# Attention of two sequences: a loop of two passes becomes one pipeline of 16 turns

## The edit

The loop is gone: the program is written out once, with 16 turns in a row (turns 0 to 7 for sequence 1, 8 to 15 for sequence 2). Load, layer norm and transposes of sequence 2 are done within turn 6, its latents, keys and values within turn 7, as jobs that share the one PSUM bank that queries and row maxima used already. Sequence 2 has its own keys and values; to find room for them the ring of the first exponential goes from 8 to 4 buffers (the other half holds x of sequence 2), and the folded weights lie where keys and values of sequence 2 come later, so they are copied to HBM in turns 0 to 3 and read back from there.

```diff
+PR_RING = 4
+TURNS = B * PAIRS
+TOKEN_JOBS = [(20, "turn", 0, 0), (37, "turn", 0, 1), (49, "turn", 1, 0), (57, "turn", 1, 1),
+              (61, "turn", 2, 0), (69, "turn", 2, 1), (73, "turn", 3, 0), (77, "turn", 3, 1)]
+LATENT_JOBS = [(20, "lat", 0, 0), (37, "lat", 1, 0), (49, "lat", 2, 0), (57, "lat", 3, 0),
+               (61, "value", 0, 0), (69, "value", 1, 0), (73, "value", 2, 0), (77, "value", 3, 0)]
+MOMENTS_AT = {6: 0, 24: 1, 52: 2, 64: 3}
+RSTD_AT = {8: 0, 26: 1, 54: 2, 66: 3}
+NORM_AT = {14: 0, 32: 1, 58: 2, 70: 3}
...
+    if p == PAIRS - 2:
+        jobs = jobs + TOKEN_JOBS
+    if p == PAIRS - 1:
+        jobs = jobs + LATENT_JOBS
...
-        pr = sb("pr", [P, RING, BLK])
+        both = sb("pr", [P, KT * D])
+        pr = both[:, 0:PR_RING * BLK].rearrange("p (r n) -> p r n", n=BLK)
+        x_next = both[:, PR_RING * BLK:].rearrange("p (t d) -> p t d", d=D)
...
-                        if not (first and s < RING):
-                            wait_lo(act, p, s - RING)
-                        act.activation(pr[:, s % RING, 0:w], src, ACT.Exp).then_inc(S["probs"], 1)
+                        if not (first and s < PR_RING):
+                            wait_lo(act, p, s - PR_RING)
+                        act.activation(pr[:, s % PR_RING, 0:w], src, ACT.Exp).then_inc(S["probs"], 1)
...
+                        if p == PAIRS - 2 and s in RSTD_AT:
+                            rstd_next(RSTD_AT[s])
+                        if p == PAIRS - 2 and s == 0:
+                            pool.wait_ge(S["staged"], 2 * DMA * PAIRS)
+                            pool.wait_ge(S["kept"], DMA * KEPT)
+                            pool.wait_ge(S["lo_pool"], POOL_LOS * p + los_before(1, False))
+                            fill(1)
...
+                        if p == PAIRS - 2 and s in MOMENTS_AT:
+                            moments_next(MOMENTS_AT[s])
+                        if p == PAIRS - 2 and s in NORM_AT:
+                            norm_next(NORM_AT[s])
...
-            with nc.Fori(0, B) as b:
-                nc.disable_value_cache = True
-                build_attention(nc, A, w["x"][b], y_dram[b], recip_rows, zero_rows, x_slots)
-                nc.disable_value_cache = False
+            build_attention(nc, A, w["x"], y_dram, recip_rows, zero_rows, x_slots, m_kept, n_kept)
```

More of the change, by code:

```diff
@@ L186, with turn_jobs @@
 FIRST_SPLITS = 7
+FIRST_JOBS = QB + FIRST_ROWS
+def turn_jobs(p):
+    jobs = [j for j in BANK_JOBS if p < TURNS - 1 or j[2] < 2]
+    if p == PAIRS - 2:
+        jobs = jobs + TOKEN_JOBS
+    if p == PAIRS - 1:
+        jobs = jobs + LATENT_JOBS
+    return sorted(jobs)
+JOBS = [turn_jobs(p) for p in range(TURNS)]
+JOBS_BEFORE = [FIRST_JOBS + sum(len(j) for j in JOBS[:p]) for p in range(TURNS)]
 ON_DVE = [s % STEPS in (10, 20, 30) for s in range(2 * STEPS)]
@@ L277, in build_attention @@
         lat = rec[:, :, :].rearrange("p q n -> p (q n)")
-        x = pr[:, :, :].rearrange("p r (t d) -> p (r t) d", d=D)
+        x = both[:, :].rearrange("p (t d) -> p t d", d=D)
+        x_next = both[:, PR_RING * BLK:].rearrange("p (t d) -> p t d", d=D)
+        lat_next = both[0:LD, PR_RING * BLK:]
         st, mv, rs, ve = (y[:, i, 0:KT * n].rearrange("p (t n) -> p t n", n=n)
                           for i, n in enumerate((6, 2, 1, 1)))
-        x_v = x_seq.rearrange("(t p) d -> p t d", p=P)
-        ps, xh, xl, kh, kl, va, vc = (T[k] for k in ("ps", "xt_hi", "xt_lo", "k_hi", "k_lo", "v_hi", "v_lo"))
+        st_next, mv_next = sb("st_next", [P, 2, 6]), sb("mv_next", [P, TPB, 2])
+        x_v = [x_in[b].rearrange("(t p) d -> p t d", p=P) for b in range(B)]
+        ps, xh, xl, khs, kls, vas, vcs = (T[k] for k in ("ps", "xt_hi", "xt_lo", "k_hi", "k_lo", "v_hi", "v_lo"))
+        kh, kl, va, vc = khs[0], kls[0], vas[0], vcs[0]
         SCORE_BANK, MAX_BANK, Y_BANK, BANK = 0, 3, 5, 7
@@ L303, in first_max_steps, with jobs_at, jobs_to @@
             return steps[:TPB], steps[TPB:]
-        def jobs_at(s, last):
-            kept = [j for j in BANK_JOBS if not (last and j[2] == 2)]
-            return [(n, j) for n, j in enumerate(kept) if j[0] == s]
+        def jobs_at(s, p):
+            return [(JOBS_BEFORE[p] + n, j) for n, j in enumerate(JOBS[p]) if j[0] == s]
+        def jobs_to(p, *job):
+            at = [n for n, j in enumerate(JOBS[p]) if j[1:] == job]
+            return JOBS_BEFORE[p] + at[0] + 1
         def splits_at(s, last):
@@ L312, in splits_at, with rows_to @@
             return [(n, j) for n, j in enumerate(kept) if j[0] == s]
[L314 to L324, removed]
+        def rows_to(p, head, qb):
+            if any(j[1:] == ("row", head, qb) for j in JOBS[p]):
+                return jobs_to(p, "row", head, qb)
+            return jobs_to(p - 1, "row", head + 2, qb) if p else first_row_job(qb) + 1
+        NSPLITS = len(SPLITS)
         def turns(eng, turn):
-            for p in range(PAIRS):
-                turn(p, p == 0, p == PAIRS - 1)
+            for p in range(TURNS):
+                turn(p, p == 0, p == TURNS - 1)
         def block_jobs(job, s, after, p, first):
@@ L345, in late_jobs @@
                     if STEPS * half + block_end(qb) + after >= 2 * STEPS:
-                        job(PAIRS - 1, half, qb)
+                        job(TURNS - 1, half, qb)
         def split_waits(p, head, qb, first):
-            jobs = [n for n, j in enumerate(BANK_JOBS) if j[1:] == ("proj", 2, qb)]
-            read = FIRST_JOBS + NJOBS * p + jobs[0] + 1
             if head == 1:
-                return (project_job(QB - 1) + 1, None) if first else (FIRST_JOBS + NJOBS * (p - 1) + jobs[0] + 1, 2 * STEPS * p)
-            return read, 2 * STEPS * p + STEPS * (head - 2) + block_end(qb) + 1
+                return (project_job(QB - 1) + 1, None) if first else (jobs_to(p - 1, "proj", 2, qb), 2 * STEPS * p)
+            return jobs_to(p, "proj", 2, qb), 2 * STEPS * p + STEPS * (head - 2) + block_end(qb) + 1
         def wait_lo(eng, p, s):
@@ L380, in stage, with keep, bring_back, load_next @@
                         sp.wait_ge(S["bank_made"], projected)
-                    sp.dma_start(f32(stage_hi[:, :, :]), f32(T["m_hi"][:, pair, :, :])).then_inc(S["staged"], DMA)
-                    sp.dma_start(f32(stage_lo[:, :, :]), f32(T["m_lo"][:, pair, :, :])).then_inc(S["staged"], DMA)
+                    if pair == PAIRS:
+                        sp.wait_ge(S["kept"], DMA * KEPT)
+                    for k, (to, name) in enumerate(((stage_hi, "m_hi"), (stage_lo, "m_lo"))):
+                        src = f32(T[name][:, pair, :, :]) if pair < PAIRS else m_kept[k, pair - PAIRS].rearrange("p (t c) -> p t c", t=DT)
+                        sp.dma_start(f32(to[:, :, :]), src).then_inc(S["staged"], DMA)
+                def keep(n):
+                    pair, k = n // 2 % PAIRS, n % 2
+                    if n < 2 * PAIRS:
+                        src = f32(T[("m_hi", "m_lo")[k]][:, pair, :, :])
+                        sp.dma_start(m_kept[k, pair].rearrange("p (t c) -> p t c", t=DT), src).then_inc(S["kept"], DMA)
+                    else:
+                        src = f32(T[("n_hi", "n_lo")[k]][:, pair, :])
+                        sp.dma_start(n_kept[k, pair], src).then_inc(S["kept"], DMA)
+                def bring_back(n):
+                    if n == 0:
+                        sp.wait_ge(S["latent_used"], 2 * STEPS * PAIRS)
+                    sp.dma_start(f32(T["nn"][:, n % 2, n // 2, :]), n_kept[n % 2, n // 2]).then_inc(S["n_back"], DMA)
+                def load_next(g):
+                    if g < 2:
+                        sp.wait_ge(S["turned"], QB)
+                    else:
+                        sp.wait_ge(S["bank_made"], jobs_to(PAIRS - 2, "turn", g - 2, 1))
+                    sp.dma_start(x_next[:, TPB * (g % 2):TPB * (g % 2 + 1), :],
+                                 x_v[1][:, TPB * g:TPB * (g + 1), :]).then_inc(S[f"loaded{g}"], DMA)
                 def divide(p, half, qb):
@@ L414, in turn @@
                             if more and (half, qb) == (0, 2):
-                                stage(p + 2, FIRST_JOBS + NJOBS * p + 8)
+                                stage(p + 2, jobs_to(p, "proj", 2, 3))
+                            n = 4 * p + 2 * half + qb // 2
+                            if qb % 2 == 0 and n < 16 * B:
+                                clear_slots(n)
+                            if qb % 2 and n < KEPT // 2:
+                                keep(2 * n)
+                                keep(2 * n + 1)
+                            if qb % 2 and 0 <= n - 4 * (PAIRS + 1) < 2 * PAIRS:
+                                bring_back(n - 4 * (PAIRS + 1))
+                            if (p, half, qb) == (PAIRS - 3, 1, 0):
+                                load_next(0)
+                            if (p, half, qb) == (PAIRS - 3, 1, 2):
+                                load_next(1)
+                            if (p, half, qb) == (PAIRS - 2, 0, 3):
```

(159 more changed lines are left out.)

26 lines of the change are left out of this document (12 added, 14 removed).

## What the kernel has to compute

```python
# B, L, D, H, HD, LD = 2, 2048, 256, 16, 64, 64
x = layernorm(x)
q = einsum("bld,dhk->blhk", x, Wq)
latent = einsum("bld,dc->blc", x, Wkv_down)
k = einsum("blc,chk->blhk", latent, Wk_up)
v = einsum("blc,chk->blhk", latent, Wv_up)
attn = softmax(where(causal, einsum("bqhd,bkhd->bhqk", q, k) / sqrt(HD), min))
y = einsum("bhqk,bkhd->bqhd", attn, v)
out = einsum("bqhd,hdo->bqo", y, Wout)
```

## Baseline

| what | value |
| --- | --- |
| median of 3 runs | 2909.42 us |
| the profiled execution | 2912.84 us |
| its span | 2911.1 us |
| mean granted TensorE clock | 0.952 |
| busy share of the span: TensorE, VectorE, ScalarE, GpSimd | 92%, 67%, 59%, 67% |

### Profiler output for the unedited kernel

The page is one execution under the profiler, slowest core; times in us unless marked ns, Lnnn a source line. Parts: engine busy times, 40 slices in busy tenths (PEclk is TensorE's granted clock), DMA queues, the critical chain, the costliest instruction groups (busy, mean ns, idle before and its releaser), DMA issues. The chain is left out here.

```text
span 2911.1 us, 47628 instructions
## 1 busy us (share of the span) xinstructions
PE 2691.3 (92%) x13656; PEld 2235.4 (77%) x13656; DVE 1954.0 (67%) x4383; ACT 1722.0 (59%) x4016; POOL 1942.0 (67%) x1739
## 2 busy tenths in 40 slices
PE   5899999999999589999999999969998999979995
PEld 4588888888888458888888888868886887768884
DVE  3777877777785377877787777535564455664466
ACT  2477777777778347777777777833323443224442
POOL 2598988998999459898899899942262321463235
PEclk9799999999999779999999999989998999879997
DMA  3011111111111101111111111144342443223553
GB/s 74 14 36 31 36 36 32 36 36 38 30 32 39 47 14 36 32 35 36 39 28 36 39 28 32 39 147 139 111 142 98 142 149 95 80 102 127 178 174 116
DMA packets 158331, 197.14 MB, mean 68 GB/s; under 512 B 57964, under 2 KB 122482, under 8 KB 157048
## 3 DMA queue, kind: packets, MB, share of 16 engines
q1 hardware_dynamic: 144760, 160.17, 18.8%
q0 software_dynamic: 12288, 33.57, 3.6%
q10 hardware_dynamic: 1024, 0.26, 0.0%
HBM read 119.95 MB, written 88.65 MB: 72 GB/s over the span
## 5 line engine op out<-in xcount | busy, mean ns | idle before, releaser
L372 POOL TENSOR_TENSOR pl<-pr,ph 128x512 fp32r<-128x512 f32 (+3 forms) x1184 | 1376.4, 1186 | 184.4 <-ACT ph L626 164.0
L623 ACT ACTIVATE pr<-ps 128x512 f32<-128x512 f32 (+3 forms) x1280 | 690.3, 539 | 401.9 <-DVE ps L751 187.6
L800 DVE TENSOR_REDUCE part<-ps 128x1 f32<-128x512 f32 (+3 forms) x1152 | 703.3, 617 | 128.7 <-PE ps L460 112.8
L626 ACT ACTIVATE ph<-ps 128x512 fp32r<-128x512 f32 (+3 forms) x1280 | 689.3, 539 | 0.0
L460 PE MATMUL ps<-k_hi,q_parts 128*128 128x512 f32 (+3 forms) x1280 | 497.1, 391 | 36.9 <-DVE part L800 32.4
L474 PE MATMUL ps<-q_parts,k_hi 128*128 128x512 f32 (+3 forms) x1280 | 483.6, 378 | 0.3
L494 PE MATMUL ps<-ph,v_hi 128*128 128x512 f32 (+3 forms) x1280 | 471.6, 368 | 2.2 <-POOL pl L372 1.8
L475 PE MATMUL ps<-q_row,k_lo 65*128 65x512 f32 (+3 forms) x1280 | 472.3, 369 | 0.0
L495 PE MATMUL ps<-ph,v_lo 128*128 128x512 f32 (+3 forms) x1280 | 468.4, 366 | 0.0
L496 PE MATMUL ps<-pl,v_hi 128*128 128x512 f32 (+3 forms) x1280 | 465.6, 364 | 0.0
L460 PEld LDWEIGHTS ps<-k_hi,q_parts 128*128 128x128 f32 x1280 | 246.0, 193 | 137.9 <-DVE part L800 60.1
(11 more groups left out here) (215 smaller groups left out, 3876.8 us busy)
## 6 DMA issues: line engine op xcount, KB each, us to landing
x_slots<-zero_rows SPq DMA_DIRECT2D x64, 296.0 KB, 4.0
work<-x_slots SPq DMA_DIRECT2D x148, 128.0 KB, 2.5
e_slots<-work SPq DMA_DIRECT2D x148, 128.0 KB, 1.7
rec<-recip_rows SPq DMA_DIRECT2D x128, 128.0 KB, 3.5
y_latent<-y_sums SPq DMA_DIRECT2D x128, 128.0 KB, 3.2
yg<-y_latent SPq DMA_DIRECT2D x32, 512.0 KB, 5.1
acc_shared<-accw SPq DMA_DIRECT2D x14, 512.0 KB, 3.7
accr<-acc_shared SPq DMA_DIRECT2D x12, 512.0 KB, 4.4
```

What stands on the lines that cost most here:

```text
L372: eng.tensor_tensor(pl[:, s % RING, 0:w], pr[:, s % RING, 0:w], f32(ph[:, s % RING, 0:w]), ALU.subtract).then_inc(sem, 1)
L623: act.activation(pr[:, s % RING, 0:w], src, ACT.Exp).then_inc(S["probs"], 1)
L626: act.activation(ph[:, s % RING, 0:w], src, ACT.Exp).then_inc(S["probs_hi"], 1)
L800: ins = dve.tensor_reduce(dst, src[:, 0:w], AX.X, ALU.max)
```

## A guess before measuring

The prediction took TensorE to set the pace within turns but not between the passes. It summed 58 + 3 - 6 - 2 = 53 us saved, giving 2856 us, range 2840 to 2872 us.

## Measured

Change in run time: -1.7%.

The kernel takes 2858.61 us (median of 4 runs, 2851.87 to 2860.21) against 2909.09 us before (median of 4). The ratio of the times is 0.9826, with a 95% interval of 0.9803 to 0.985: 50.5 us less. The profiled execution took 2851.87 us, its span is 2850.1 us and its mean granted clock 0.967.

What follows compares the result with a forecast made beforehand.

Steps and rivals of the forecast that it cites:

- The main cause: Between the two sequences' turns, TensorE idles 25.62 us or runs at clock 0.67; 87 us on the path, 58 us removable.
- TensorE's moved work: Projections, latents, maxima and transposes of sequence 2, moving into turns 6 and 7: 29 us of TensorE work at full clock.
- the boundary: Stretch between the turns of sequences 1 and 2: 87 us, of which overlapping was to take away 58 us.
- The crowded turns: Turns 6 and 7: added work brings VectorE and GpSimd close to full, holding TensorE up for about 6 us.
- The restart at a low clock: Start of turn 8: no longer at the low clock; 9.7 us at 0.67 give back 3 us.
- The ring of 4 and the copies to HBM: Shorter first-exponential ring and copies of folded weights: little cost, 2 us together, as TensorE needs older low parts anyway.
- the rival in which it couples ScalarE to GpSimd in 1280 steps: Shorter ring costs 0.06 us a step, 77 us in all, ending near 2930 us; chance of slower 0.03.

## Afterwards

### Why the prediction was right

The prediction was 2856 us, 53 us less, and the kernel lost 50.5 us. Its mechanism holds, and two of its terms were mis-sized by nearly the same amount in opposite directions.

- **The main cause** was named: TensorE, which paces the attention, stood idle or ran at a low clock between the two passes. In the trace before, 87 us lie between its last product for sequence 1 and the first score product of sequence 2; after the change there is no idle row between the two. With all of the change but the overlap and the copies to HBM that it needs (loop written out, ring of 4, zero rows stored once) the kernel took 2902.42 us, with it 2858.61 us: 44 us by the medians, 40 by the ratios, and 49 us in the attention of the two traces.
- **The hardware loop** was not priced apart. With the loop written out and no overlap the kernel took 2900.54 us, some 7 us less by the ratio (0.9975, 0.9959 to 0.9991) and 11 by the medians; from the last stores of one pass to the first load of the next it took 6.6 us in place of 11.2. These 4.6 us lie within the 87, so the sum was not wrong for them, but they did not need the overlap.
- **TensorE's moved work** was put at 29 us and is 24. Turns 6 and 7 together grew by 36.9 us (turn 6 from 107.9 to 127.3; turn 7 from 96.7, its last product included, to 114.3), and 12.8 us of that are added idle time. The step that failed was to scale 53.87 us of busy time at a granted clock of 0.67 down to 36 us at full clock: too little was taken off, and the boundary was given 5 us too little. A product that stands alone is busy for its whole run, while in a full turn the runs overlap: one of 512 columns takes 0.40 us in its rows, and the next begins 0.23 us behind it. How much of the 5 us this makes was not separated.
- **The crowded turns** were put at 6 us, and the idle time they added is 12.8 us. This is the step that failed most: VectorE's added work was priced at 18 us, with 1.38 us for four normalisations, read in a stretch where GpSimd stood still. VectorE's busy time in turn 6 grew by 22.5 us (from 86.3 to 108.7). Within turn 6, where GpSimd is busy most of the time, one normalisation takes 1372 ns in the median in place of 406, and the groups of four took 3.6 to 4.5 us. Cut to 16 of their 256 columns they still took 1289 ns in the median, so it is not the columns. With the normalisation moved to ScalarE TensorE's wait for VectorE fell from 12.9 to 6.8 us; three of the eight waits that are left, 3.0 us together, stand right behind the mean and variance of x on VectorE, and what makes the rest stays open.
- **The restart at a low clock** was put at 3 us, from 9.7 us at a granted clock of 0.67, and turn 8 takes 2.1 us less: its granted clock is 1.00 where the same turn before had 0.96. The 0.67 is the mean of a longer stretch; over those 9.7 us alone the trace has 0.51, which would have given nearly 5 us by the same working. Why the turn lost less than that was not separated.
- **The ring of 4 and the copies to HBM** were put at 2 us. With the ring of 4 alone the kernel took 2907.10 us (ratio 0.9992, 0.9979 to 1.0006), so the rival in which it couples ScalarE to GpSimd in 1280 steps, with a time near 2930 us, fell. The other turns together took 2.4 us more in the one trace compared, which is within what they differ by from run to run (turns 0 to 5 took 650.1 to 655.1 us in the seven traces). The copies to HBM were not tried alone.

So the terms, as measured: 87.6 us of boundary, less 24.1 of work that moved and 12.8 of waits, plus 2.1 for the clock, less 2.4 in the other turns, are 50.3 us but for rounding. That the sum of the prediction came so near is partly luck, as 5 us and 7 us of error had opposite signs.

### What to carry to other kernels

The boundary between two passes of a pipeline is worth its length less the work of the pacing engine that lies in it, and that has to be read from the engine's rows, not from the length of the pass. Work that moves from an empty stretch into a full one keeps its duration only where its engine shares nothing with a neighbour: before pricing it, look for the same instruction beside a busy GpSimd. Here the trace of the kernel before had two such among its 32 normalisations, of 1354 and 1355 ns, each beside a GpSimd instruction of 1.27 us, where the median is 406 ns. And a burst of such instructions costs through the two banks behind it, so the engine's mean load in the turn says little.

### What the runs showed of the hardware

A VectorE tensor_scalar on 128x256 float32 from SBUF to SBUF took 399 to 411 ns beside an idle GpSimd. Within turn 6, beside GpSimd tensor_tensor instructions that follow one another, mostly of 1.3 to 1.4 us each, 11 of 16 took 1348 to 1395 ns and the other five 400 to 712 ns. Cut to 16 columns it took 280 ns at the least and 1289 ns in the median beside them, so what it pays is the rest of GpSimd's instruction and not a slower rate. Other VectorE instructions of the same trace were not touched: the reduction of 128x512 from PSUM took 681 ns in the mean where a GpSimd instruction lay beside some of it (870 of them) and 685 ns where none did (26), the statistics of 128x256 (bn_stats, from SBUF) 413 and 412 ns. The casts of 64x512 from SBUF to SBUF were: 958 ns (121 of them) against 416 ns (7). ScalarE's activation of 256 columns took 587 to 627 ns beside the same busy GpSimd.

The Trainium skill, in SBUF — State Buffer, section SBUF: two separate sides, has a port pair that VectorE and GpSimd share as an exclusive lock, for the whole instruction, taken on VectorE's side by instructions in a 2-port mode or, against a GpSimd instruction that reads SBUF, with two inputs in SBUF. The trace agrees on the counts above: the cast and the tensor_scalar wait, the reduction from PSUM does not. From 16 to 256 columns, 280 to 400 ns, the tensor_scalar needs 0.5 ns a column, where the reduction from PSUM needs 558 and 681 ns for 384 and 512 columns, 1 ns a column.
